# Attention with an arccos kernel and a mixture of experts: VectorE takes over 512 columns of 17 half-heads, and both column sums stand ahead of the values

## The chip, the cores and the metric

One core of a Trainium2 chip. The time is that of one execution on the device in microseconds. The engines are TensorE (PE, with its weight loads PEld), VectorE (DVE), ScalarE (ACT), GpSimd (POOL) and SyncE (SP), which issues most DMAs.

## What is computed

Cut to what matters (x is 2 x 2048 x 256, 16 heads of 16, float32):

```python
x = x + attn(layernorm(x))          # then x = x + moe(layernorm(x))

# attn, for each batch and head, q and k normalised to length 1
cos = q @ k.T                                            # 2048 x 2048
score = (1 + arccos(clip(cos, -1 + 1e-7, 1 - 1e-7))) ** -3.2
n_r, n_c = score.sum(-1), score.sum(-2)
k_t = score / n_r[:, None] / n_c[None, :]
out = (k_t / k_t.sum(-1, keepdims=True)) @ v             # then the output projection

# moe: softmax over 16 experts plus a bias, the best 2, each D x D with a bias,
#      and the mean of 2 shared experts; u + routed + shared
```

## The kernel before

**Half-heads.** The two batches have 32 heads; each is worked on as two half-heads, n = 4k + m with k = 0 to 15 (a pass) and m = 0 to 3. A half-head is 8 tiles of 128 keys by 2048 queries, held in X[:, m % 2]. It goes through this chain:

- TensorE computes the cosines twice, once for clip and once for mult (L1053).
- VectorE's clip (L1233) brings them into X, two instructions of 1024 columns per tile. GpSimd squares them (L1520).
- ScalarE takes Ln (L1604) and Sigmoid (L1615, four pieces of two tiles); VectorE's mult (L1247) multiplies the result by the cosines; ScalarE takes Arctan (L1623, pieces of tiles 0 to 3, 4 to 5, 6 to 7), a second Ln (L1631) and Exp (L1651, two pieces of four tiles; L1647 where Exp adds up its own rows).
- For the first 512 columns of tile 0 (WIDTH) the last three of these steps are left out: GpSimd does them with a power series (L1524 to L1551).
- VectorE adds up the scores of each piece (the sum, L1259; none for the second piece of m = 0 and 3 in the tail), and scales v by the result (the value, L1263 and L1272). TensorE then adds 8 tiles of score times value (the adds, L1079, 64 instructions).

**Emissions.** Every engine's program is a loop over n. In emission n VectorE does, in this order: sum and value of n for piece 0, then for piece 1; mult of n + 1; every second time a copy of the result (L1478); side work; clips of n + 2. TensorE does the cosines for mult's first tile, the adds of n, the cosines for mult's other tiles, those for the clips, and side work. ScalarE does the second Ln and Exp of n, then Ln, Sigmoid and Arctan of n + 1. So the first Arctan of n + 1 needs mult's first four tiles, and those behind the first need the adds of n.

**Stages.** The side work differs. From k = 0, m = 3 to the end of k = 4 (stage "weights") it prepares tokens and expert weights: token_raw and weights (L1439, L1442, L1453) stand between the two sums, token_norms (L1393 to L1415) behind the second value. Passes 5 to 7 have none. Passes 8 to 15 (stage "tail") run the mixture of experts for the first batch: a residual in m = 0 (L1293 to L1302), a normalisation in m = 1 (L1309 to L1325), the choice of experts in m = 2 (side_choose, L1335 to L1349), and in m = 2 and 3 the gathers (L1361), one scalar_tensor_tensor of 256 columns per expert, two behind each clip tile. Behind the last half-head a last block scales the result of the last heads (L1954 to L1967) and runs projection and experts for the second batch.

Of the kernel before, what the change touches and what calls it, by code (L numbers as in the profile page):

```python
# [5 lines left out]
def pre_ln_arccos_attention_moe_kernel(nc, x, w_qkv, b_qkv, w_out, b_out, centroids, expert_biases,  # L6
# [39 lines left out]
    POWER_STEPS = 2 + 3 * PAIRS  # L46

# [16 lines left out]
    with ctx:  # L64
# [573 lines left out]
        power_ok = sem("power_ok")  # L638
        score_ok = sem("score_ok")
# [240 lines left out]

        def ends(k, m):

            return isinstance(k, int) and 4 * k + m == NB - 1

        with nc.Block() as block:
            @block.sync
            def _(sp):
# [89 lines left out]
                def emit(k, m, beside):  # L977
# [36 lines left out]
                    else:  # L1014
                        head = 2 * k + m // 2
                        hold(sp, sum_ok, head + 1)
                        sp.dma_start(head_out[bass.ds(head, 1)].rearrange("o j r s -> (o j r) s"),
                                     evac[:, :]).then_inc(head_stored, 16)
                        if ends(k, m):

                            for dst, row in sum_rows:
                                for own, q in sum_halves:
                                    sp.dma_start(dst[own + 4 * (H - 1):own + 4 * H, :], evac[row:P:32, q]).then_inc(t_sums, 16)
                            sp.dma_start(raw[P - HD:P, KC - 1, :], evac[0:HD, :]).then_inc(raw_in, 16)
# [24 lines left out]
            def _(pe):  # L1049
# [127 lines left out]
                def emit(k, m, beside):  # L1177
# [18 lines left out]
                    if beside == "tail" and not starts(k, m) and not ends(k, m):  # L1196
                        side_work(k, m)
# [27 lines left out]
            def _(dve):  # L1225
# [23 lines left out]
                def values(k, m, piece, beside):  # L1249
# [6 lines left out]
                    elif not ends(k, m):  # L1256
                        if a == 0 and powered(k, m):
                            hold(dve, power_ok, n)
                        nc.vector.reduce_sum(ncol[:, a:b], X[:, m % 2, a:b, :], AX.X).then_inc(sums_ok, 1)  # L1259
                        dve.wait_ge(sums_ok, n * len(EXP_PIECES) + piece + 1)  # L1260
# [195 lines left out]
                def emit(k, m, beside):  # L1456
# [5 lines left out]
                    for piece in range(len(LAST_PIECES if ends(k, m) else EXP_PIECES)):  # L1462
                        values(k, m, piece, beside)
                        if piece == 0 and owed(k, m, beside):
                            before = (k, m - 1) if m else (k - 1, 3)
                            token_raw(*before)
                            weights(*before)
                    if beside == "weights":
                        token_norms(k, m)
                    if has(k, m + 1):  # L1470
# [8 lines left out]
                    if beside == "tail" and not starts(k, m):  # L1479
                        if m == 0:  # L1480
                            steps[0] = SCALE_STEPS + (k - SIDE) * PAIR_STEPS
                        side_work(k, m)
# [111 lines left out]
            def _(act):  # L1594
# [22 lines left out]
                def angles(k, m):  # L1617

                    n = 4 * k + m
                    for a, b in ATAN_PIECES:  # L1620
                        act.wait_ge(cos_ok, mults(n, b - 1))
                        own = rest_of(k, m, a, b)
                        nc.scalar.activation(own, own, ACT.Arctan).then_inc(atan_ok, 1)  # L1623

                def scores(k, m, beside):
# [4 lines left out]
                    own = rest_of(k, m, 0, BT)  # L1630
# [11 lines left out]
                    for piece, (a, b) in enumerate(EXP_PIECES):  # L1642
# [7 lines left out]
                        own = rest_of(k, m, a, b)  # L1650
                        nc.scalar.activation(own, own, ACT.Exp, scale=POWER).then_inc(score_ok, 1)  # L1651

                def emit(k, m, beside):
# [10 lines left out]
                    if has(k, m + 1):  # L1664
                        logs(k, m + 1)
                        halves(k, m + 1)
                        angles(k, m + 1)
# [33 lines left out]
                angles(0, 0)  # L1701
                periods(act, emit)

# [27 lines left out]
        with nc.Block() as block:  # L1731
# [36 lines left out]
            def _(sp):  # L1768
# [17 lines left out]
                sp.wait_ge(scale_ok, 1)  # L1786
# [32 lines left out]
            def _(pe):  # L1819
# [8 lines left out]
                pe.wait_ge(t_in, NC * 16)  # L1828
# [51 lines left out]
                pe.wait_ge(attn_ok, G)  # L1880
                u_rows(0, 0)
                logits(0, 0)

# [236 lines left out]
```

## Time and profile before

| | us |
|---|---|
| median of 3 runs | 5073.23 (5072.58 to 5076.3) |
| the profiled execution | 5075.29 |
| its span, first to last instruction | 5073.1 |
| busy: ScalarE | 4710.3 (93%) |
| busy: VectorE | 4132.7 (81%) |
| busy: GpSimd | 3291.8 (65%) |
| busy: TensorE | 2972.2 (59%) |

Busy times are sums over the whole span. Which engine is waited for differs from stage to stage, so the stages have to be read one by one, in the timelines of the engines: each line there is one or more like instructions in a row, with the idle time of the engine ahead of them in brackets and what ended it.

### The profile page before, as it was taken

The page shows a single profiled execution, that of the slowest core. Times are in us where ns is not written, and L with a number is a line of the kernel's source. Part 1 is how long each engine was busy: PE and PEld are TensorE (multiplying, and loading weights), DVE is VectorE, ACT ScalarE, POOL GpSimd, SP SyncE. Part 2 cuts the span into 40 slices and gives each one's busy share as a digit, 9 for nine tenths or more (in the row PEclk, how much of TensorE's full clock was granted, in tenths as well). Part 3 has the DMA queues.
Part 4 walks back from the last instruction along what each step waited for, and adds up shares of the span by engine and source line. Part 5 has one row for each costly group of instructions (what it writes and reads, how often), then busy time and mean ns, then how long its engine had stood idle before and what let it go on. Part 6 is the DMA issues. An engine that isn't in the chain of part 4 may idle for free.

```text
span 5073.1 us, 39588 instructions
## 1 busy us (share of the span) xinstructions
PE 2972.2 (59%) x10488; PEld 808.5 (16%) x10622; DVE 4132.7 (81%) x4298; ACT 4710.3 (93%) x1261; POOL 3291.8 (65%) x1980
## 2 busy tenths in 40 slices
PE   5555545555555455565555656565655566466799
PEld 3001111111111000000011111111111111121344
DVE  5778898898889778777788787878888797878577
ACT  4999999999999999999999999999999999999521
POOL 3467777877787767666776677666766676667000
PEclk8667887887788766756678778697968778786899
DMA  2000000000000000000010001010100101010200
GB/s 94 5 7 22 23 26 27 23 29 18 29 23 25 30 11 11 11 7 6 13 30 31 32 27 38 10 46 10 48 17 26 37 27 37 7 49 2 85 33 13
DMA packets 98905, 132.71 MB, mean 26 GB/s; under 512 B 37095, under 2 KB 74614, under 8 KB 98743
## 3 DMA queue, kind: packets, MB, share of 16 engines
q1 hardware_dynamic: 97167, 127.55, 8.0%
q0 software_dynamic: 576, 2.10, 0.1%
q10 hardware_dynamic: 1000, 1.31, 0.1%
q8 instruction: 51, 0.84, 0.1%
q14 instruction: 111, 0.91, 0.1%
HBM read 98.82 MB, written 31.98 MB: 26 GB/s over the span
## 4 chain that ended last, share of the span: by engine, by line
ACT 56%; issue 17%; DVE 16%; PE 7%; DVEq 0%; DMA 0%; ACTq 0%; SPq 0%
ACT X L1631 15%; ACT X L1623 11%; ACT X L1615 9%; ACT X L1604 8%; ACT X L1651 8%; DVE ncol L1259 6%; DVE X L1247 4%; PE psum L1871 3%; ACT X L1647 2%; DVE X L1233 1%; ACT L1615 1%; PE psum L1079 1%; PE psum L1053 1%; PE psum L1094 1%; ACT L1628 1%
## 5 line engine op out<-in xcount | busy, mean ns | idle before, releaser
L1053 PE MATMUL psum<-stacks 128*128 128x512 bf16 x3962 | 1536.2, 477 | 909.5 <-DVE X L1247 490.5
L1520 POOL TENSOR_TENSOR X<-X 128x2048 f32<-128x2048 f32 x504 | 1797.4, 3601 | 101.3 <-DVE X L1233 101.3
L1247 DVE TENSOR_TENSOR X<-psum,X 128x1024 f32<-128x1024 f32 x1024 | 1180.7, 1217 | 324.8 <-ACT X L1615 312.4
L1079 PE MATMUL psum<-X,vp 128*32 128x512 f32 x4096 | 674.7, 822 | 1039.0 <-DVE vp L1272 1039.0
L1233 DVE TENSOR_SCALAR X<-psum 128x1024 f32<-128x1024 f32 x1024 | 1194.5, 1218 | 62.0 <-PE psum L1053 31.0
L1259 DVE TENSOR_REDUCE ncol<-X 128x4 f32<-128x8192 f32 x111 | 963.5, 8680 | 276.4 <-ACT X L1651 250.5
L1615 ACT ACTIVATE X<-X 128x4096 f32<-128x4096 f32 x256 | 904.9, 3606 | 0.7
L1623 ACT ACTIVATE X<-X 128x4096 f32<-128x4096 f32 (+2 forms) x192 | 871.7, 4603 | 28.2 <-DVE X L1247 28.1
L1604 ACT ACTIVATE X<-X,consts 128x10240 f32<-128x10240 f32 x126 | 889.7, 7108 | 0.0
L1631 ACT ACTIVATE X<-X,consts 128x15872 f32<-128x15872 f32 (+1 forms) x64 | 866.4, 13537 | 0.8
L1651 ACT ACTIVATE X<-X 128x7680 f32<-128x7680 f32 (+1 forms) x111 | 748.7, 6785 | 2.0
L1053 PEld LDWEIGHTS psum<-stacks 128*128 128x128 bf16 x4096 | 255.2, 102 | 2218.3 <-DVE X L1247 1159.4
L1532 POOL TENSOR_TENSOR square_t<-X 128x512 f32<-128x512 f32 x62 | 64.5, 1040 | 819.0 <-DVE X L1247 819.0
L1541 POOL TENSOR_TENSOR series<-series,square_t 128x512 f32<-128x512 f32 x372 | 475.6, 1279 | 67.0 <-POOL series L1545 55.3
L1545 POOL TENSOR_TENSOR series<-series,pair 128x512 f32<-128x512 f32 x372 | 475.5, 1278 | 31.3 <-POOL series L1541 11.4
L1079 PEld LDWEIGHTS psum<-X,vp 128*32 128x32 f32 x4096 | 155.3, 145 | 1535.1 <-DVE vp L1272 858.8
L1094 PE MATMUL psum<-V,u_t 128*128 128x512 f32 (+1 forms) x576 | 268.8, 597 | 4.4 <-DVE rows L1361 4.4
L1524 POOL TENSOR_SCALAR pair<-X 128x512 f32<-128x512 f32 x372 | 232.4, 625 | 31.1
L1871 PE MATMUL psum<-X 128*128 128x512 f32 (+1 forms) x576 | 245.5, 577 | 0.5 <-DVE X L2054 0.5
L1559 POOL CAST V<-V 128x512 bf16<-128x512 f32 x16 | 9.8, 610 | 240.7 <-DVE V L1410 240.7
L2054 DVE SCALAR_TENSOR_TENSOR X<-psum,X 128x256 f32<-128x256 f32 x240 | 104.2, 478 | 58.1 <-PE psum L1871 54.0
L1361 DVE SCALAR_TENSOR_TENSOR rows<-psum,gate,rows 128x256 f32<-128x256 f32 x256 | 122.9, 480 | 23.8 <-PE psum L1094 19.3
(213 smaller groups left out, 2029.1 us busy)
## 6 DMA issues: line engine op xcount, KB each, us to landing
V<-expert_w SPq DMA_DIRECT2D x64, 512.0 KB, 3.5
stacks<-qk_parts SPq DMA_DIRECT2D x256, 64.0 KB
stacks<-qk_parts SPq DMA_DIRECT2D x62, 192.0 KB
head_out<-evac SPq DMA_DIRECT2D x32, 256.0 KB, 2.0
qk_parts<-V SPq DMA_DIRECT2D x192, 32.0 KB, 1.6
qk_parts<-X SPq DMA_DIRECT2D x42, 128.0 KB, 2.0
expert_w<-u_t SPq DMA_DIRECT2D x17, 256.0 KB, 2.6
rows<-in_L_ffn_Wr_dram SPq DMA_DIRECT2D x16, 256.0 KB, 2.9
```

Source lines behind the costliest of these rows:

```text
L1053: return nc.tensor.matmul(dst, stacks[:, 1, buf, keys:keys + P], stacks[:, 0, buf, q0:q0 + n], start=True, stop=True)
L1079: mm = nc.tensor.matmul(ps_sum[32 * j:32 * j + 32, :], vp[:, i, :], X[:, m % 2, i, j * 512:(j + 1) * 512], start=(m % 2 == 0 and i == 0), ...
L1233: nc.vector.tensor_scalar(X[:, m % 2, i, j * CW:(j + 1) * CW], ps_cos[j % 2], -CLIP, CLIP, ALU.max, ALU.min).then_inc(cos_ok, 1)
L1247: nc.vector.tensor_tensor(part, ps_cos[j % 2], part, ALU.mult).then_inc(cos_ok, 1)
L1259: nc.vector.reduce_sum(ncol[:, a:b], X[:, m % 2, a:b, :], AX.X).then_inc(sums_ok, 1)
L1520: nc.gpsimd.tensor_tensor(own, own, own, ALU.mult).then_inc(square_ok, 1)
L1541: nc.gpsimd.tensor_tensor(series[:, :], series[:, :], square_t[:, :], ALU.mult).then_inc(series_ok, 1)
L1604: nc.scalar.activation(own, own, ACT.Ln, bias=one_c, scale=-1.0).then_inc(log_ok, 1)
L1615: nc.scalar.activation(own, own, ACT.Sigmoid, scale=-0.5).then_inc(half_ok, 1)
L1623: nc.scalar.activation(own, own, ACT.Arctan).then_inc(atan_ok, 1)
L1631: nc.scalar.activation(own, own, ACT.Ln, bias=theta_c, scale=-2.0).then_inc(log2_ok, 1)
L1651: nc.scalar.activation(own, own, ACT.Exp, scale=POWER).then_inc(score_ok, 1)
```

## The change

1. Stage "weights": token_raw and weights go ahead of the sums. In all stages both sums stand together, and both values behind them (values now wait for both sums). The sums' lines are then L1297, the values' L1307 and L1316.
2. In 17 half-heads (m = 1, 2, 3 of passes 5 to 7; m = 1 of passes 8 to 15) ScalarE's Arctan, second Ln and Exp leave out 512 columns more, and VectorE does these with a polynomial by Horner's rule: 15 operations of 512 columns, the running value in PSUM, two behind each clip tile of the emission before. Their sum waits for the last of them.
3. For k = 15, m = 2 the choice of experts goes ahead of mult on VectorE, and on TensorE ahead of the cosines for mult.
4. The last result's four DMA issues are split between SyncE and ScalarE's queue. In the last block the scales are computed in two halves, TensorE's products of the second half behind the first projection, and three of four products of scaled come behind the first normalisation.

```diff
+    HORNER_STEPS = len(HALF_POWER) + 1
+        def doubled(k, m, beside):
+            if beside == "":
+                return m in (1, 2, 3) and not (isinstance(k, int) and k == 0)
+            return beside == "tail" and m == 1
-        def rest_of(k, m, a, b):
-            skip = WIDTH if a == 0 and powered(k, m) else 0
+        def rest_of(k, m, a, b, beside):
+            skip = WIDTH * (powered(k, m) + doubled(k, m, beside)) if a == 0 else 0
...
+        def chosen_early(k, m):
+            return isinstance(k, int) and k == LAST and m == 2
+        def last_sums(engine, a):
+            own, q = sum_halves[a]
+            for dst, row in sum_rows:
+                engine.dma_start(dst[own + 4 * (H - 1):own + 4 * H, :], evac[row:P:32, q]).then_inc(t_sums, 16)
...
+                def horner(k, m, beside, s):
+                    own, done = X[:, m % 2, 0, WIDTH:2 * WIDTH], horner_ok[beside]
+                    if s:
+                        dve.wait_ge(done, (horned(k, m, beside) - 1) * HORNER_STEPS + s)
+                    if s == 0:
+                        nc.vector.tensor_scalar(ps_misc, own, HALF_POWER[-1], None, ALU.mult).then_inc(done, 1)
+                    elif s < HORNER_STEPS - 2:
+                        nc.vector.scalar_tensor_tensor(ps_misc, ps_misc, HALF_POWER[-1 - s], own, ALU.add, ALU.mult
+                                                       ).then_inc(done, 1)
+                    elif s == HORNER_STEPS - 2:
+                        nc.vector.tensor_scalar(own, ps_misc, HALF_POWER[0], None, ALU.add).then_inc(done, 1)
+                    else:
+                        nc.vector.scalar_tensor_tensor(own, ps_misc, HALF_POWER[0], own, ALU.add, ALU.mult
+                                                       ).then_inc(done, 1)
...
-                    for piece in range(len(LAST_PIECES if ends(k, m) else EXP_PIECES)):
-                        values(k, m, piece, beside)
-                        if piece == 0 and owed(k, m, beside):
-                            before = (k, m - 1) if m else (k - 1, 3)
-                            token_raw(*before)
-                            weights(*before)
+                    if owed(k, m, beside):
+                        before = (k, m - 1) if m else (k - 1, 3)
+                        token_raw(*before)
+                        weights(*before)
...
+                        for piece in range(len(EXP_PIECES)):
+                            sums(k, m, piece, beside)
+                        for piece in range(len(EXP_PIECES)):
+                            values(k, m, piece, beside)
...
+                    if chosen_early(k, m):
+                        side_work(k, m)
...
                     for i in range(BT):
                         if has(k, m + 2):
                             clip(k, m + 2, i)
+                        if has(k, m + 1) and doubled(k, m + 1, beside):
+                            for s in range(2 * i, min(2 * i + 2, HORNER_STEPS)):
+                                horner(k, m + 1, beside, s)
...
                 pe.wait_ge(scale_ok, 1)
                 for c in range(KC):
-                    for a in range(2):
-                        mm = nc.tensor.matmul(ps_scale[c][:, a * 256:(a + 1) * 256], sel[:, 2 * c + a, :], scl,
-                                              start=True, stop=True)
+                    mm = nc.tensor.matmul(ps_scale[c][:, 0:P], sel[:, 2 * c, :], scl[:, 0:P], start=True, stop=True)
+                mm.then_inc(sb_ps, 1)
...
-                for j in range(G):
-                    scaled(0, j)
+                scales(slice(0, P))
+                scaled(0, 0)
+                scales(slice(P, 256))
                 residual(0, 0)
                 centred(0, 0)
+                for j in range(1, G):
+                    scaled(0, j)
```

The first place is VectorE in the stage "weights", from the clips of one emission to the sums of the next (k = 1, m = 0). L1439, L1442 and L1453 are the copies of token_raw and weights, L1259 the sums, L1263 and L1272 the values. Before:

```order
L1233 TENSOR_SCALAR X<-psum 128x1024 x6
L1446 TENSOR_TENSOR rows2<-rows2,u2_t 128x512
L1259 TENSOR_REDUCE ncol<-X 128x4
L1263 RECIPROCAL vp<-ncol 128x4
L1272 TENSOR_TENSOR vp<-V,vp 128x4x16
L1439 COPY V<-psum 128x512
L1442 COPY V<-psum 128x256
L1453 TENSOR_SCALAR u2_t<-psum 128x512
L1259 TENSOR_REDUCE ncol<-X 128x4
L1263 RECIPROCAL vp<-ncol 128x4
L1272 TENSOR_TENSOR vp<-V,vp 128x4x16
```

After, with the same operations as L1483, L1486, L1497 (copies), L1297 (sums), L1307 and L1316 (values):

```order
L1253 TENSOR_SCALAR X<-psum 128x1024 x6
L1490 TENSOR_TENSOR rows2<-rows2,u2_t 128x512
L1483 COPY V<-psum 128x512
L1486 COPY V<-psum 128x256
L1497 TENSOR_SCALAR u2_t<-psum 128x512
L1297 TENSOR_REDUCE ncol<-X 128x4 x2
L1307 RECIPROCAL vp<-ncol 128x4
L1316 TENSOR_TENSOR vp<-V,vp 128x4x16
L1307 RECIPROCAL vp<-ncol 128x4
L1316 TENSOR_TENSOR vp<-V,vp 128x4x16
```

The copies moved from between the sums to ahead of them, and the first value behind the second sum.

The second place is VectorE in the tail, at the end of an emission m = 0 (k = 8): mult of m = 1, clips of m = 2, then the residual's side work and the sums of m = 1. Before:

```order
L1247 TENSOR_TENSOR X<-psum,X 128x1024 x16
L1286 SCALAR_TENSOR_TENSOR V<-V 64x512
L1287 RECIPROCAL V<-V 64x512
L1233 TENSOR_SCALAR X<-psum 128x1024 x16
L1293 TENSOR_TENSOR V<-V 128x512
L1295 TENSOR_TENSOR rows2<-psum,rows2 128x512
L1299 BN_STATS small2<-rows2 128x6 x2
```

After, from the fifth of the eight clip tiles on (the clips are L1253 there, the Horner steps L1275 to L1282):

```order
L1253 TENSOR_SCALAR X<-psum 128x1024 x2
L1277 SCALAR_TENSOR_TENSOR psum<-psum,X 128x512 x2
L1253 TENSOR_SCALAR X<-psum 128x1024 x2
L1277 SCALAR_TENSOR_TENSOR psum<-psum,X 128x512 x2
L1253 TENSOR_SCALAR X<-psum 128x1024 x2
L1277 SCALAR_TENSOR_TENSOR psum<-psum,X 128x512
L1280 TENSOR_SCALAR X<-psum 128x512
L1253 TENSOR_SCALAR X<-psum 128x1024 x2
L1282 SCALAR_TENSOR_TENSOR X<-psum,X 128x512
L1337 TENSOR_TENSOR V<-V 128x512
```

The 16 clips that stood in one row now have two Horner steps behind each tile of two, one behind the last.

## Rows read from the trace of the kernel before

**Rows 1.** Waits of ScalarE, 600 to 1650 us: total, times, longest.

```profile
ACT X L1623 <- DVE X L1247: 26.9, 15, 2.4
```

**Rows 2.** Timeline, VectorE, stage "weights": start, us, instruction, [idle before <-releaser].

```profile
1148.48 8.69 DVE L1259 TENSOR_REDUCE ncol<-X 128x4 f32<-128x8192 f32 x1 [6.78 <-ACT X L1651]
...
1157.68 2.98 DVE L1272 TENSOR_TENSOR vp<-V,vp 128x64 f32<-128x64 f32 x1 [0.18 <-DVE vp L1263]
...
1162.11 8.67 DVE L1259 TENSOR_REDUCE ncol<-X 128x4 f32<-128x8192 f32 x1
...
1177.54 18.73 DVE L1247 TENSOR_TENSOR X<-psum,X 128x1024 f32<-128x1024 f32 x16
```

**Rows 3.** Timeline of the same stretch: GpSimd's squares, TensorE's adds.

```profile
1139.19 21.39 POOL L1520 TENSOR_TENSOR X<-X 128x2048 f32<-128x2048 f32 x6
...
1160.72 5.38 PE L1079 MATMUL psum<-X,vp 128*32 128x512 f32 x32 [15.49 <-DVE vp L1272]
```

**Rows 4.** Timeline, ScalarE: Arctan in pass 6, Exp in pass 8, Arctan in pass 10.

```profile
2053.96 6.59 ACT L1623 ACTIVATE X<-X 128x7680 f32<-128x7680 f32 x1
...
2582.71 13.52 ACT L1651 ACTIVATE X<-X 128x7680 f32<-128x7680 f32 x2
...
3201.09 6.59 ACT L1623 ACTIVATE X<-X 128x7680 f32<-128x7680 f32 x1
```

**Rows 5.** Groups by shape, ScalarE, Exp: count, busy us, mean ns, idle.

```profile
L1651 ACT ACTIVATE X<-X 128x7680 f32<-128x7680 f32 x62 | 409.5, 6605 | 2.0
...
L1651 ACT ACTIVATE X<-X 128x8192 f32<-128x8192 f32 x49 | 343.6, 7013 | 0.0
```

**Rows 6.** Groups by shape, VectorE: the gather step; 512 columns in PSUM, in SBUF.

```profile
L1361 DVE SCALAR_TENSOR_TENSOR rows<-psum,gate,rows 128x256 f32<-128x256 f32 x256 | 122.9, 480 | 23.8 <-PE psum L1094 19.3
...
L451 DVE TENSOR_TENSOR psum<-psum,X 128x512 f32<-128x512 f32 x16 | 11.1, 696 | 6.5 <-PE psum L559 6.3
L1410 DVE TENSOR_TENSOR V<-V,small 128x512 f32<-128x512 f32 x16 | 11.1, 693 | 0.5
```

**Rows 7.** Timeline, VectorE, tail: gather tiles, two single sums, plain clips.

```profile
3011.60 0.99 DVE L1361 SCALAR_TENSOR_TENSOR rows<-psum,gate,rows 128x256 f32<-128x256 f32 x2
3012.90 2.36 DVE L1233 TENSOR_SCALAR X<-psum 128x1024 f32<-128x1024 f32 x2 [0.31 <-DVE rows L1361]
...
3030.82 8.69 DVE L1259 TENSOR_REDUCE ncol<-X 128x4 f32<-128x8192 f32 x1 [0.37 <-DVE rows L1361]
...
3050.31 15.93 DVE L1247 TENSOR_TENSOR X<-psum,X 128x1024 f32<-128x1024 f32 x14 [1.26 <-PE psum L1053]
...
3143.49 18.74 DVE L1233 TENSOR_SCALAR X<-psum 128x1024 f32<-128x1024 f32 x16
...
3605.90 8.69 DVE L1259 TENSOR_REDUCE ncol<-X 128x4 f32<-128x8192 f32 x1 [0.37 <-DVE rows L1361]
...
3624.58 4.62 DVE L1247 TENSOR_TENSOR X<-psum,X 128x1024 f32<-128x1024 f32 x4 [0.27 <-PE psum L1053]
```

**Rows 8.** Timeline, VectorE: first sums of passes 6, 8, 9 and 10.

```profile
2017.91 8.69 DVE L1259 TENSOR_REDUCE ncol<-X 128x4 f32<-128x8192 f32 x1 [8.18 <-ACT X L1651]
2089.29 8.69 DVE L1259 TENSOR_REDUCE ncol<-X 128x4 f32<-128x8192 f32 x1 [7.04 <-ACT X L1651]
...
2594.57 8.69 DVE L1259 TENSOR_REDUCE ncol<-X 128x4 f32<-128x8192 f32 x1
...
2876.92 8.69 DVE L1259 TENSOR_REDUCE ncol<-X 128x4 f32<-128x8192 f32 x1 [0.18 <-issue]
...
3164.59 8.69 DVE L1259 TENSOR_REDUCE ncol<-X 128x4 f32<-128x8192 f32 x1 [2.36 <-ACT X L1651]
...
3238.19 8.68 DVE L1259 TENSOR_REDUCE ncol<-X 128x4 f32<-128x8192 f32 x1
```

**Rows 9.** Timeline, VectorE and TensorE at the start of the last block.

```profile
4771.99 1.75 DVE L1955 RECIPROCAL X<-X 128x256 f32<-128x256 f32 x1
...
4773.89 3.75 PE L1825 MATMUL psum<-X 128*128 128x256 f32 x8 [9.77 <-DVE X L1955]
```

More of the change, by code:

```diff
@@ L1016, in emit @@
                         hold(sp, sum_ok, head + 1)
+                        if ends(k, m):
+                            last_sums(sp, 0)
                         sp.dma_start(head_out[bass.ds(head, 1)].rearrange("o j r s -> (o j r) s"),
                                      evac[:, :]).then_inc(head_stored, 16)
[L1019 to L1024, printed above, removed]
                     if beside == "weights":
@@ L1195, in emit @@
                         clip(k, m + 2, 0)
-                    if beside == "tail" and not starts(k, m) and not ends(k, m):
+                    if beside == "tail" and not (starts(k, m) or ends(k, m) or chosen_early(k, m)):
                         side_work(k, m)
@@ L1247, in mult, with sums @@
                         nc.vector.tensor_tensor(part, ps_cos[j % 2], part, ALU.mult).then_inc(cos_ok, 1)
-                def values(k, m, piece, beside):
+                def horner(k, m, beside, s):
[12 more added lines that the diff above has]
+                                                       ).then_inc(done, 1)
+                def sums(k, m, piece, beside):
                     n = 4 * k + m
@@ L1258, in values @@
                             hold(dve, power_ok, n)
+                            if doubled(k, m, beside):
+                                hold(dve, horner_ok[beside], horned(k, m, beside) * HORNER_STEPS)
                         nc.vector.reduce_sum(ncol[:, a:b], X[:, m % 2, a:b, :], AX.X).then_inc(sums_ok, 1)
-                        dve.wait_ge(sums_ok, n * len(EXP_PIECES) + piece + 1)
+                def values(k, m, piece, beside):
+                    n = 4 * k + m
+                    a, b = (LAST_PIECES if ends(k, m) else EXP_PIECES)[piece]
+                    if not ends(k, m):
+                        dve.wait_ge(sums_ok, (n + 1) * len(EXP_PIECES))
                     wait(dve, sum_ps, (n - 1) * BT + b)
@@ L1461, in emit @@
                         todo = []
-                    for piece in range(len(LAST_PIECES if ends(k, m) else EXP_PIECES)):
-                        values(k, m, piece, beside)
-                        if piece == 0 and owed(k, m, beside):
-                            before = (k, m - 1) if m else (k - 1, 3)
-                            token_raw(*before)
-                            weights(*before)
+                    if owed(k, m, beside):
+                        before = (k, m - 1) if m else (k - 1, 3)
+                        token_raw(*before)
+                        weights(*before)
+                    if ends(k, m):
+                        for piece in range(len(LAST_PIECES)):
+                            sums(k, m, piece, beside)
+                            values(k, m, piece, beside)
+                    else:
+                        for piece in range(len(EXP_PIECES)):
+                            sums(k, m, piece, beside)
+                        for piece in range(len(EXP_PIECES)):
+                            values(k, m, piece, beside)
                     if beside == "weights":
                         token_norms(k, m)
+                    if chosen_early(k, m):
+                        side_work(k, m)
                     if has(k, m + 1):
@@ L1621, in angles @@
                         act.wait_ge(cos_ok, mults(n, b - 1))
-                        own = rest_of(k, m, a, b)
+                        own = rest_of(k, m, a, b, beside)
                         nc.scalar.activation(own, own, ACT.Arctan).then_inc(atan_ok, 1)
@@ L1649, in scores @@
                             continue
-                        own = rest_of(k, m, a, b)
+                        own = rest_of(k, m, a, b, beside)
                         nc.scalar.activation(own, own, ACT.Exp, scale=POWER).then_inc(score_ok, 1)
@@ L1666, in emit @@
                         halves(k, m + 1)
-                        angles(k, m + 1)
+                        angles(k, m + 1, beside)
                 def first_square(i):
```

34 lines of the change are left out of this document (24 added, 10 removed).

## The prediction

> **What bounds the kernel now.** I read the page's busy line first (in the table above: ScalarE is the busiest engine by far), then the waits of ScalarE, then the timelines of ScalarE and VectorE beside each other. ScalarE's work is the chain Ln, Sigmoid, Arctan, Ln, Exp of 64 half-heads. It leaves that chain for one reason only: the Arctan waits for VectorE's mult, 26.9 us in 15 half-heads of the weights stage (600 to 1650 us), 1.8 each [rows 1]. Elsewhere VectorE waits for ScalarE: it stands idle ahead of the first column sum, 7 to 8 us in passes 5 to 7, 2.4 in most of the tail's m=1, 0.2 or none at its start [rows 8].
>
> The reader should see in the weights stage why mult is late [rows 2]. The first sum starts at 1148.48, then come a value whose multiply takes 2.98 (it ends when GpSimd's squares end, at 1160.58 [rows 3]), three copies, the second sum from 1162.11, the norms, and mult only at 1177.54.
>
> **One rule for everything.** After the change both sums run, then both values, then all 64 adds of TensorE, and only behind the adds the cosines for mult's second tile. Call l the lateness of the first sum against Exp's first piece. A half-head with a single sum on VectorE shows the rest of the way: from that sum to mult's second tile 18.68 in one case and 19.49 in another, both times waiting for TensorE last [rows 7]. I take 19.05, add 8.6 for the second sum (8.69 [rows 2], less 0.1 by which neighbours overlap, see below) and 6.8 for three tiles (14 mults, seven tiles, in 15.93 [rows 7]): mult's fourth tile, which the first Arctan needs, is done 34.5 after the first sum starts (34.1 to 34.9). ScalarE is ready for that Arctan 36.05 after an on-time sum in passes 5 to 7 (2017.91 to 2053.96) and 36.5 in the tail's m=1 (3164.59 to 3201.09) [rows 4, 8]. So ScalarE stalls for l - 1.55 there, and l - 2.0 in the tail, if that is above nothing.
>
> **The change part by part.**
>
> *Order in the weights stage.* The copies move into the 6.78 us ahead of the first sum [rows 2]; what they need is there in time, since TensorE has been idle for 15.49 us at 1160.72, so since 1145.2 [rows 3]. The values come after the squares, so the 2.98 goes too. Then l is 0 and the margin 1.5: the stalls go. I take all of them, -27. If the margin is missing the gain is smaller, but even adds of the slow case leave 1.1.
>
> *What a Horner run costs VectorE.* Per half-head 15 operations of 512 columns on PSUM. No row shows this operation with immediates; a two-tensor one on PSUM of this size takes 696 ns, in SBUF 693 [rows 6]. Neighbours that need nothing of each other overlap: 14 mults take 15.93 and 4 take 4.62, so one starts 1.13 after the last and lasts 1.23, 0.1 more [rows 7]; a step that waits for nothing would follow after 0.60. Where the second needs the first, that overlap is gone: two gather steps of 256 columns take 0.99 [rows 7], 0.03 more than twice the 0.48 of the group [rows 6]. So the two steps behind a clip tile cost 0.72 + 0.60 = 1.32. Seven such pairs and the last step make 9.8. Clips in a plain stretch go at 1.17 (16 in 18.74), in the gather tiles at 1.13 (2 in 2.36) [rows 7]; that lets 0.4 of it be made good: **9.4**. All of it moves the next sum back, less the idle time ahead of it. Bounds: 8.4, if no step waits for the one before it; and 11.9, if each clip behind a pair also stands the 0.31 that it stands in the gather tiles [rows 7]. The 2.98 of [rows 2] is an SBUF pair beside GpSimd and further away, since a Horner step has only one of its tensors in SBUF; I keep it out.
>
> The Trainium skill (VectorE: DVE Perf Modes, Rules for kernel authors) advises copying PSUM data to SBUF first where many operations follow, which speaks against a running value in PSUM; its errata table has 62 cycles more for a PSUM source, an estimate of 1.0 us per run of 15 at 0.96 GHz. Here 696 against 693 shows no such difference, so by the trace nothing would be won in SBUF; by the page the sum below would come out some 12 us lower with the value there.
>
> *What it gives ScalarE.* 512 columns less in Exp are 7013 - 6605 = 408 ns [rows 5]; Arctan and the second Ln about the same, so 1.25 per half-head and 21 in 17. It also makes Exp end 1.25 earlier, which adds to l.
>
> *Passes 5 to 7.* m=1: l = 9.4 + 1.25 - 8.18 = 2.5, stall 0.9. Mult then ends later by 0.7 more than ScalarE does, so m=2: 9.4 + 1.25 - 7.04 + 0.7 = 4.3, stall 2.75; m=3, with the room of m=1: 3.15, stall 1.6 [rows 8]. Stalls of 5.25 against a gain of 3.75 per pass: +1.5, a little less where there is more room; together **+3** (from -11, no stall at all, to +13, by the slow adds and 0.5 more per run).
>
> *Tail, m=1.* In six of the eight passes I take the idle time of 3164.59, 2.36: l = 9.4 + 1.25 - 2.36 = 8.3, stall 6.3, less 1.25: +5.05 each, 30. The pass at 2876.92 has 0.18: +7.2; at 2594.57 there is none, and the sum starts 5 us behind Exp's first piece already: +12.4 [rows 4, 8]. Sum +50. In m=2 behind it VectorE is about 1 us later still; where that sum was late already, as at 3238.19, whose column sum follows a clip without idle time [rows 8], a stall of about 1 comes on top, in three passes: +3. **+53** (from +25 to +75 with the bounds above).
>
> *The end.* The choice of experts in the last pass goes ahead of mult, into time in which VectorE waits for Sigmoid; I cost it at nothing, as that wait is longer than its 3.5 us once both sums run first; without that cover it costs up to 3.5. The reciprocal's 1.75 is cut in two and 8 scale products of 3.75 us become 2 of about 0.95 [rows 9]: -0.9 - 2.8. Two of four DMA issues go to another queue, and with the choice made earlier the gathers no longer hold the last values back; I put these at -2 (no row shows them apart; -4 to 0). The six products that are put off come back later, beside other work or in part on the path. **-6** (from -8 to 0).
>
> **Sum.** -27 + 3 + 53 - 6 = +23. The profiled execution is 5075.3, its span 5073.1, the median 5073.2; on the median that gives 5096.
>
> **The rivals.**
>
> *A, faster: the step is short.* If a Horner step on 512 columns were as cheap as the gather's on 256, 0.48 [rows 6] (it takes a constant where the gather reads a column of the gate), a run would cost 7 x 0.89, 6.2. Then l in passes 5 to 7 stays below 1.55 and the whole 11 us of gain stand; in the tail the stall is 3.1 in six passes, so +1.85 each, and the other two +13 together: -27 - 11 + 24 - 6 = -20, 5053. The sign turns at a run of about 7.6 us, 0.58 per step. Against it: the 512-column rows lie near 695, in PSUM and in SBUF [rows 6].
>
> *B, no difference.* Adds at the quick case (0.4 less per stall) and steps without a wait between (1.0 less) take 1.4 from each of some 20 stalls: about 26 less, 5070, and either alone some 5078 to 5088; the case is all that ends between 5063 and 5083. For it: both lie inside the rows; against it: both must hold.
>
> *C, worse.* The 0.31 behind each pair also holds for Horner tiles: 2.5 us per run, in 17 runs, nearly all of it on the path by then: +40, 5135. For it: the gather rows; against it: there a wait of its own stands behind the pair, and here none does.
>
> *D, it doesn't do what it says in the weights stage.* Copies that must wait for TensorE now hold the sums behind them, and the 27 stay: 5123. Against it: the 15.49 of [rows 3].
>
> The Trainium skill (VectorE: DVE Perf Modes, The DRAIN you can't avoid) says that a semaphore behind each operation costs nothing extra. The 0.99 of [rows 7] disagrees by about 0.1 per step; by the page the 1.0 of B would hold by itself, 5078, and its chance is part of B's.
>
> **How the numbers follow.** Forecast 0.60, A 0.11, B 0.18, C 0.06, D 0.05. A measurement of this kernel tells about 0.2%, 10 us, from no change: faster 0.12, same 0.18, slower 0.70. The range takes the forecast with its bounds and B: 5066 to 5118; A, C and D lie outside it.
>
> **What would show it.** In the new profile: no wait of Arctan for mult between 600 and 1650; Horner operations near 0.70 with the clip tiles of those half-heads 3.6 apart; waits of Arctan for mult of about 1 to 3 us in passes 5 to 7 and 6 in the tail's m=1; ScalarE's busy time down by some 21. Horner rows of 0.5 or less, or tail stalls of under 3, would make the prediction wrong to the fast side; clip tiles 4 apart to the slow side.

## The result and the profile after

The changed kernel is slower: 5086.76 us median (5085.09 to 5090.12, 12 runs) against 5075.08 (5072.58 to 5077.75, 12 runs), ratio 1.0023 with a 95% interval of 1.0014 to 1.0032. That is +11.7; forecast were +23 and a range that holds it. The profiled executions differ by 11.3 in their spans (5073.1 and 5084.4).

Such a sum says little, since 44 us were won and 55 lost. The starts of ScalarE's second Ln cut both spans into stages. Timeline of ScalarE before (start, length, instruction), the Ln of half-heads 4, 20, 32 and 63:

```profile
469.98 13.52 ACT L1631 ACTIVATE X<-X,consts 128x15872 f32<-128x15872 f32 x1
...
1640.61 13.53 ACT L1631 ACTIVATE X<-X,consts 128x15872 f32<-128x15872 f32 x1
...
2497.13 13.52 ACT L1631 ACTIVATE X<-X,consts 128x15872 f32<-128x15872 f32 x1
...
4726.33 13.95 ACT L1631 ACTIVATE X<-X,consts 128x16384 f32<-128x16384 f32 x1
```

The same four in the changed kernel (there L1688):

```profile
469.50 13.52 ACT L1688 ACTIVATE X<-X,consts 128x15872 f32<-128x15872 f32 x1
...
1611.58 13.53 ACT L1688 ACTIVATE X<-X,consts 128x15872 f32<-128x15872 f32 x1
...
2470.31 13.52 ACT L1688 ACTIVATE X<-X,consts 128x15872 f32<-128x15872 f32 x1
...
4752.39 13.95 ACT L1688 ACTIVATE X<-X,consts 128x16384 f32<-128x16384 f32 x1
```

Differences of neighbouring starts, after less before:

| stage (half-heads) | measured | forecast |
|---|---|---|
| ahead of it | -0.5 | 0 |
| weights (4 to 20) | -28.6 | -27 |
| passes 5 to 7 (20 to 32) | +2.2 | +3 |
| tail (32 to 63) | +52.9 | +53 |
| end (63 to the last instruction) | -14.7 | -6 |
| sum | +11.3 | +23 |

**Weights stage.** Of the 26.9 us of [rows 1] nothing is left: between 600 and 1650 us ScalarE no longer waits for mult. What [rows 2] showed reads now like this on VectorE (L1483, L1486 and L1497 are the copies, L1297 the sums, L1316 the value):

```profile
1127.82 0.69 DVE L1483 COPY V<-psum 128x512 f32<-128x512 f32 x1 [3.10 <-PE psum L1181]
...
1132.33 17.28 DVE L1297 TENSOR_REDUCE ncol<-X 128x4 f32<-128x8192 f32 x2 [2.89 <-ACT X L1708]
...
1150.13 0.23 DVE L1316 TENSOR_TENSOR vp<-V,vp 128x64 f32<-128x64 f32 x1 [0.18 <-DVE vp L1307]
```

The copies stand in what was idle time (3.10 of it they wait for TensorE themselves), the idle time that is left is 2.89 in place of 6.78, and the value takes 0.23 in place of 2.98.

**Horner steps and the tail.** One group by shape (mean ns), and VectorE at the end of m = 0 in pass 10 with the start of m = 1:

```profile
L1277 DVE SCALAR_TENSOR_TENSOR psum<-psum,X 128x512 f32<-128x512 f32 x204 | 141.7, 695 | 3.5
```

```profile
3151.87 1.42 DVE L1277 SCALAR_TENSOR_TENSOR psum<-psum,X 128x512 f32<-128x512 f32 x2
3153.20 2.35 DVE L1253 TENSOR_SCALAR X<-psum 128x1024 f32<-128x1024 f32 x2
3155.46 1.42 DVE L1277 SCALAR_TENSOR_TENSOR psum<-psum,X 128x512 f32<-128x512 f32 x2
...
3163.48 17.28 DVE L1297 TENSOR_REDUCE ncol<-X 128x4 f32<-128x8192 f32 x2
...
3182.20 2.36 DVE L1267 TENSOR_TENSOR X<-psum,X 128x1024 f32<-128x1024 f32 x2
3191.79 15.93 DVE L1267 TENSOR_TENSOR X<-psum,X 128x1024 f32<-128x1024 f32 x14 [7.24 <-PE psum L1071]
```

A clip tile with its pair comes every 3.59 us, of which the pair costs 1.33 (3151.87 to 3153.20); the idle time of 2.36 ahead of this half-head's first sum [rows 8] is gone. Mult's second tile now waits 7.24 for TensorE, which has all 64 adds to do behind the values. ScalarE pays for it:

```profile
3198.70 13.62 ACT L1680 ACTIVATE X<-X 128x7680 f32<-128x7680 f32 x3 [7.06 <-DVE X L1267]
```

From 1610 to 2460 us, and from there to 4754, the waits of ScalarE (total, times, longest) are:

```profile
ACT X L1680 <- DVE X L1267: 12.6, 8, 2.0
```

```profile
ACT X L1680 <- DVE X L1267: 54.4, 10, 7.2
ACT small L1715 <- DVE small L1346: 10.1, 1, 10.1
```

These 64.5 us in the tail, less 10 that eight half-heads save ScalarE and 1.2 that it waited before, leave 53.3 of stalls, close to the 52.9.

**The end.** Chain of the work that ended last, changed kernel (start, us, what):

```profile
4766.37 13.37 ACT X L1696 x14
...
4779.98 0.22 DVE vp L1316
...
4780.24 3.69 PE psum L1097 x32
...
4783.95 0.70 DVE evac L1531
...
4789.56 0.30 DVE X L2021
...
4790.99 1.21 PE psum L1884 x4
```

And the same stretch before:

```profile
4723.20 30.68 PE psum L1094 x68
...
4757.05 7.12 PE psum L1079 x64
4764.19 0.70 DVE evac L1478
...
4771.53 0.44 DVE X L1954
4771.99 1.76 DVE X L1955
...
4773.89 3.77 PE psum L1825 x8
...
4780.54 0.44 DVE X L1978
```

Before, 68 gather products of the experts led to the last values, and then 64 adds were still to do. After, Exp leads to them, half of the adds are done by then, and 32 follow. The first residual (L1978 before, L2046 after) stands in VectorE's timeline of the changed kernel at

```profile
4795.01 0.42 DVE L2046 TENSOR_TENSOR X<-psum,X 128x256 f32<-128x256 f32 x1 [1.05 <-PE psum L1900]
```

So the 14.7 fall into four parts:

- From the Ln of half-head 63 to the copy of the last result (L1531, before L1478) it is 31.6 us in place of 37.9: 6.3.
- From there to the first operation on the landed sums (L2021, before L1954) it is 5.6 in place of 7.3: 1.7.
- From there to the first residual it is 5.45 in place of 9.01: 3.6. TensorE was granted 0.50 of its full clock there, its lower level (1.2 GHz), in both kernels.
- Behind the residual it is 289.44 in place of 292.58: 3.1. In the first 20 us of it TensorE was granted 0.84, and 0.70 before.

### The profile page after: what moved, and what is told of

Its sections match the earlier page's. It is cut to its first block, busy times and chain, and to the rows that moved or that the text cites. A ratio compares the mean times of both kernels' runs of the same rounds, so it can differ in the third digit from the quotient of the medians.

```text
span 5084.4 us, 40064 instructions
## 1 busy us (share of the span) xinstructions
PE 2760.0 (54%) x10492; PEld 785.8 (15%) x10626; DVE 4186.5 (82%) x4555; ACT 4689.1 (92%) x1261; POOL 3292.9 (65%) x1980
## 4 chain that ended last, share of the span: by engine, by line
ACT 50%; issue 20%; DVE 17%; PE 8%; DVEq 1%; DMA 0%; ACTq 0%; SPq 0%
ACT X L1688 12%; ACT X L1661 9%; ACT X L1680 9%; ACT X L1672 9%; ACT X L1708 7%; DVE X L1267 6%; DVE X L1253 4%; PE psum L1097 3%; DVE ncol L1297 3%; PE psum L1935 3%; ACT X L1704 1%; ACT L1672 1%; DVE psum L1277 1%; DVE rows L1405 1%; ACT L1685 1%
## 5 line engine op out<-in xcount | busy, mean ns | idle before, releaser
L1071 PE MATMUL psum<-stacks 128*128 128x512 bf16 x3962 | 1425.0, 447 | 1056.7 <-DVE X L1267 516.7
L1253 DVE TENSOR_SCALAR X<-psum 128x1024 f32<-128x1024 f32 x1024 | 1195.5, 1217 | 57.7 <-PE psum L1071 28.7
L1097 PE MATMUL psum<-X,vp 128*32 128x512 f32 x4096 | 589.4, 740 | 1138.0 <-DVE vp L1316 1138.0
L1297 DVE TENSOR_REDUCE ncol<-X 128x4 f32<-128x8192 f32 x111 | 959.7, 8681 | 147.6 <-ACT X L1708 120.6
L1688 ACT ACTIVATE X<-X,consts 128x15872 f32<-128x15872 f32 (+2 forms) x64 | 859.1, 13424 | 0.8
L1708 ACT ACTIVATE X<-X 128x7680 f32<-128x7680 f32 (+2 forms) x111 | 741.4, 6720 | 2.0
L1602 POOL TENSOR_TENSOR series<-series,pair 128x512 f32<-128x512 f32 x372 | 475.0, 1277 | 31.2 <-POOL series L1598 11.4
L1097 PEld LDWEIGHTS psum<-X,vp 128*32 128x32 f32 x4096 | 144.2, 133 | 1566.1 <-DVE vp L1316 855.5
L1277 DVE SCALAR_TENSOR_TENSOR psum<-psum,X 128x512 f32<-128x512 f32 x204 | 141.7, 695 | 3.5
```

What stands on the lines that cost most here:

```text
L1071: return nc.tensor.matmul(dst, stacks[:, 1, buf, keys:keys + P], stacks[:, 0, buf, q0:q0 + n], start=True, stop=True)
L1097: mm = nc.tensor.matmul(ps_sum[32 * j:32 * j + 32, :], vp[:, i, :], X[:, m % 2, i, j * 512:(j + 1) * 512], start=(m % 2 == 0 and i == 0), ...
L1253: nc.vector.tensor_scalar(X[:, m % 2, i, j * CW:(j + 1) * CW], ps_cos[j % 2], -CLIP, CLIP, ALU.max, ALU.min).then_inc(cos_ok, 1)
L1688: nc.scalar.activation(own, own, ACT.Ln, bias=theta_c, scale=-2.0).then_inc(log2_ok, 1)
```

## The experiments

Theory: a stall of Arctan is the lateness of VectorE's first sum less a fixed slack. The new order of the sums takes slack away by putting all adds behind both sums; the Horner steps make the sum late; so the two halves of the change work against each other wherever they meet. Rivals: the order alone costs the tail its time; the Horner steps cost their time in any order; the end's gain is TensorE's clock. The stages of every run, in us against before, cut as above, from the one profiled execution of each:

| run | weights | passes 5 to 7 | tail | end | span |
|---|---|---|---|---|---|
| changed kernel | -28.6 | +2.2 | +52.9 | -14.7 | +11.3 |
| no Horner steps | -28.5 | 0.0 | +2.7 | -12.1 | -38.3 |
| old order outside weights | -28.3 | -11.4 | +26.8 | -12.0 | -25.8 |
| old order, Horner in 5 to 7 | -28.3 | -11.4 | +3.6 | -7.7 | -44.3 |
| choice late | -28.3 | +3.0 | +53.4 | -4.7 | +22.7 |
| 8 steps | -28.5 | -11.5 | +15.2 | -13.8 | -38.9 |
| running value in SBUF | -28.5 | +206.6 | +231.5 | -12.2 | +397.0 |
| scales in one piece | -28.5 | +3.2 | +52.9 | -7.8 | +20.5 |
| best of the stages | -28.5 | -11.5 | +0.2 | -13.0 | -53.5 |
| copies ahead alone | -22.4 | 0.0 | +1.1 | -16.5 | -39.5 |
| values behind alone | -23.8 | +0.2 | +3.2 | -14.7 | -35.3 |

(The rest of a span, up to 1.6, lies ahead of half-head 4.)

All runs but "choice late" and "scales in one piece" have the changed kernel's code behind the Ln of half-head 63, and yet their ends gain from 7.7 to 16.5. Three things differ. Up to the copy of the last result it is 31.6 in most, but 33.9 in runs 3 and 6, whose 64 adds stand behind the gathers and take 8.7 at a granted clock of 0.81 (in run 1 they take 7.15 at 1.00). The sums take 4.1 to 7.9 from there to the first operation on them, and that operation 0.3 to 2.4. Behind the first residual it is 288.0 to 291.7: the two shortest (runs 8 and 9) had 0.96 of TensorE's full clock in the first 20 us, the two longest (runs 1 and 3) 0.81 and 0.80.

So a few us at the end of a single execution are no measure of an edit unless the chain shows where they lie. The rival on the clock falls for the third of the four parts above, and for most of the first, as run 4 gives back 5.7 of its 6.3; for the 3.1 behind the residual it stays open.

**1. Without Horner steps.**

```diff
         def doubled(k, m, beside):
-            if beside == "":
-                return m in (1, 2, 3) and not (isinstance(k, int) and k == 0)
-            return beside == "tail" and m == 1
+            return False
```

> The change without its Horner part: ScalarE does the 512 columns of all 17 half-heads itself, everything else stays (both sums first, copies ahead, early choice, new end). Theory: the tail loses its 53 us to the Horner steps, because both sums and all adds now stand between them and mult. Then Arctan waits for mult in k = 8, m = 1 alone (about 3.5 us); against before -28.6 in the weights stage, 0 in passes 5 to 7, +2 in the tail, -15 at the end: about -41, 5034. Rival: the order of the sums alone costs the tail half of it (the adds stand later, TensorE is slower there): then stalls of 3 us stay in m = 1 and the time is about 5060.

Measured: 5037.3 against 5076.0 in the same runs, ratio 0.9924 (0.9907 to 0.9940). The waits of ScalarE from 600 to 4690 us:

```profile
ACT X L1678 <- DVE X L1265: 4.0, 4, 2.3
```

2.3 of it is k = 8, m = 1. So the order costs the tail next to nothing by itself, and the rival falls; the Horner steps behind this order cost it 50.

**2. The old order outside the weights stage**

```diff
-                    if ends(k, m):
-                        for piece in range(len(LAST_PIECES)):
+                    if not (beside == "weights" or owed(k, m, beside)):
+                        for piece in range(len(LAST_PIECES if ends(k, m) else EXP_PIECES)):
                             sums(k, m, piece, beside)
                             values(k, m, piece, beside)
```

(each value then waits for its own sum).

> The change with the old order of sum, value, sum, value outside the weights stage; the Horner steps stay in all 17 half-heads. Theory: the two parts of the change work against each other; with the first value between the sums the first 32 adds lie beside the second sum, and mult's second tile can follow some 23.4 us after the first sum instead of 28.3. Passes 5 to 7 then have no stall (-11), the tail's m = 1 stalls by 2 instead of 7 (+1 each with ScalarE's gain), k = 8 some 8: about -28.6 - 11 + 15 - 15 = -40, 5035. Rival: the Horner steps cost what they cost VectorE in whatever order: no change against the changed kernel, 5085 to 5090.

Measured: 5047.6 against 5076.0, 0.9942 (0.9925 to 0.9958), by 39 faster than the changed kernel with the same Horner steps. In passes 5 to 7 the rival falls: they keep ScalarE's whole gain. In the tail about half of it stands: the Horner steps still cost some 23 there (+26.8, against +3.6 without them in run 3), and +15 was expected. Waits from 2700 to 4600 us are

```profile
ACT X L1681 <- DVE X L1267: 21.2, 9, 3.5
```

3.5 in five passes, and not 2; k = 8 adds 10.3 of waiting for the residual and 1.1 for mult. The Horner steps there cost more than the 1.25 they give ScalarE in either order.

**3. The old order, Horner steps in passes 5 to 7 alone.** As run 2, and:

```diff
-            return beside == "tail" and m == 1
+            return False
```

> As the run before, and the Horner steps in passes 5 to 7 alone (9 half-heads). Theory: no stall of Arctan is left anywhere; -28.6 in the weights stage, -11 in passes 5 to 7, about 0 in the tail, -15 at the end: -55, 5020, faster than both kernels. Rival (Horner costs in whatever order): passes 5 to 7 stay at +2, 5034.

Measured: 5026.6 (5020.6 to 5031.1), 0.9898 (0.9882 to 0.9915). The weights stage and passes 5 to 7 came as expected. In the tail 4.4 us of waits are left in 5 half-heads, where none was expected, and the end gained 7.7 and not 15, and differs from the changed kernel's by the things told under the table: 2.3 lie up to the copy of the last result, 2.7 in the landing of the sums and the operation behind it, 2.0 behind the residual. The four executions lie 10 us apart, and the profiled one is the slowest.

**4. The choice of experts late again.**

```diff
         def chosen_early(k, m):
-            return isinstance(k, int) and k == LAST and m == 2
+            return False
```

> The change with the choice of experts of k = 15, m = 2 back behind mult and on TensorE behind the cosines; the rest stays. Theory: of the 14.7 us that the end gained, 6.3 come from the choice, since the last gathers then end before Exp and half of the last adds are done when Exp ends; late, the gathers hold the last values back again: about +6 against the changed kernel, 5093. Rival: the end's gain is the halved scales, the split issues and TensorE's clock: no change, 5086 to 5088, and the last values still wait for Exp.

Measured: 5098.1 (5096.7 to 5099.3), against before 1.0043 (1.0026 to 1.0060); 11 above the changed kernel, 10.0 of it at the end. The chain shows the gathers back ahead of the last values, and all 64 adds behind them:

```profile
4750.32 30.41 PE psum L1112 x68
...
4783.91 7.12 PE psum L1097 x64
```

Up to the copy of the last result that is 5.7, close to the 6 expected. The other 4 are a longer landing of the sums (5.48 in place of 4.13 in the chains), a longer operation behind it (1.65 in place of 0.30) and 1.6 behind the first residual. All three also differ between kernels with the same end, so the edit is not shown to be their cause.

**5. Eight Horner steps in place of 15** (part of the polynomial is left out).

```diff
-    HORNER_STEPS = len(HALF_POWER) + 1
+    HORNER_STEPS = 8
```

> The changed kernel with 8 Horner steps in place of 15 (part of the polynomial is left out, so the scores of these columns are others). It tells whether the stall is the lateness of the first sum less a fixed slack. Theory: the run takes 4.6 us less, so in the tail's m = 1 the first sum is late by some 3.9 in place of 8.4 and Arctan stalls 2.6 in place of 7.16, a drop as large as the run's; passes 5 to 7 lose their stalls and gain the whole 11. In sum -28.6 - 11 + 20 - 15 = -35 against before, 5041. Rival: the stall comes from something other than the length of the run (TensorE's adds, a queue): the stalls stay at 6 to 7.

Measured: 5036.1, one execution. Waits from 2700 to 4700 us, to be set beside 48.8 in 8 in the same passes of the changed kernel:

```profile
ACT X L1680 <- DVE X L1267: 17.8, 9, 2.8
```

In m = 1 the stall is 1.4 to 2.8 in place of about 7.1, as the run is 4.6 shorter (23.61 in place of 28.25 from the first clip to the sum in pass 11). From pass to pass the stall falls by 2.8 to 5.8, on average by 4.7: it follows the length of the run, about one to one.

**6. The running value in SBUF.**

```diff
+        horner_t = sb("horner_t", [P, WIDTH], fp32)
...
-                        nc.vector.tensor_scalar(ps_misc, own, HALF_POWER[-1], None, ALU.mult).then_inc(done, 1)
+                        nc.vector.tensor_scalar(horner_t[:, :], own, HALF_POWER[-1], None, ALU.mult).then_inc(done, 1)
```

(and so in the other steps).

> The changed kernel with the running value of the Horner steps in SBUF in place of PSUM; all else stays. By the page of the Trainium skill (VectorE: DVE Perf Modes, errata table) a step is 65 ns shorter, 1.0 per run: 12 us less than the changed kernel, 5075. By the rows 696 (PSUM) and 693 (SBUF): no difference, 5087. Third: the multiply of the values, an SBUF pair, took 2.98 in place of 0.23 while GpSimd's squares ran, and the Horner steps stand beside the squares of the same clips; then a step takes 1.5 to 3 us, a run 10 to 30 us more, and the time is 5200 or above.

Measured: 5472.6, one execution, 386 more than the changed kernel, as the third forecast had it. A step takes 2307 ns on average, the shortest 673:

```profile
L1278 DVE SCALAR_TENSOR_TENSOR horner_t<-horner_t,X 128x512 f32<-128x512 f32 x204 | 470.6, 2307 | 3.5
```

VectorE's pairs beside GpSimd's squares of the same stretch:

```profile
2132.84 4.68 DVE L1278 SCALAR_TENSOR_TENSOR horner_t<-horner_t,X 128x512 f32<-128x512 f32 x2
...
2139.71 4.68 DVE L1278 SCALAR_TENSOR_TENSOR horner_t<-horner_t,X 128x512 f32<-128x512 f32 x2
```

```profile
2132.99 3.98 POOL L1578 TENSOR_TENSOR X<-X 128x2048 f32<-128x2048 f32 x1 [2.89 <-DVE X L1254]
...
2139.86 3.98 POOL L1578 TENSOR_TENSOR X<-X 128x2048 f32<-128x2048 f32 x1 [2.89 <-DVE X L1254]
```

The first step of a pair lasts as long as the square beside it (4.0), the second 0.7, and the squares come apart by 6.87, since each needs the next clip. The Trainium skill (SBUF — State Buffer, Who interferes with whom) says that a VectorE instruction with two SBUF inputs and a GpSimd instruction that reads SBUF share a port pair and one blocks the other in full; the trace agrees with 2307 against 695 ns. The Trainium skill's rule (VectorE: DVE Perf Modes, Rules for kernel authors) that favours SBUF where many operations follow does not hold here, beside a busy GpSimd.

**7. The scales in one piece.**

```diff
-                scales(slice(0, P))
-                scaled(0, 0)
-                scales(slice(P, 256))
+                scales(slice(0, P))
+                scales(slice(P, 256))
+                for j in range(G):
+                    scaled(0, j)
                 residual(0, 0)
                 centred(0, 0)
-                for j in range(1, G):
-                    scaled(0, j)
```

(on TensorE all eight products stand ahead of the first projection).

> The changed kernel with the last block's scales in one piece again: both halves of the reciprocal and all eight products ahead of the first projection, all four products of scaled ahead of the first residual; early choice and split DMA issues stay. Theory: from the landing of the sums to the first residual the changed kernel takes 5.45 us where before took 9.0; this gives 3.5 of it back: the time from the second Ln of the last half-head to the end goes from 332 to about 335. Rival: the products that were put off had cost as much later on: 332.

Measured: 5095.6, one execution; the end takes 339.0 in place of 332.1. The 7.0 are twice what was expected. 4.0 lie up to the first residual, close to the 3.5 expected: the chain here has

```profile
4792.14 0.30 DVE X L2021
...
4801.60 0.44 DVE X L2046
```

which makes 9.46 in place of the changed kernel's 5.45. Of the other 3, 0.3 is a longer landing of the sums, and 2.6 come behind the residual. Busy times by stretch (us, each engine's busy us and count, then the granted clock) for the 20 us behind it, changed kernel and this one:

```profile
4795.01:4815.01 20.00, 16.90 (x50) 9.10 (x50) 13.12 (x48) 6.04 (x12) 0.12 (x1) 0.84 0.19 63
```

```profile
4801.60:4821.60 20.00, 14.66 (x32) 7.68 (x33) 10.49 (x38) 5.85 (x10) 0.00 (x0) 0.69 0.19 61
```

0.84 against 0.69 of the full clock: the products that were put off are work for TensorE at the start of this stretch, and it got its faster level (2.4 GHz) sooner. The other runs agree: every kernel that puts these products off had 0.80 to 0.96 there and took 288.0 to 291.7 behind the residual; the two that don't, before and this one, had 0.70 and 0.69 and took 292.6 and 292.1. So putting them off went with 0.4 to 4.6 us in single executions; that the clock is the whole of this is not shown.

**8. The best of each stage**: both sums first in the weights stage and the tail (but not in k = 8, m = 1), the old order with Horner steps in passes 5 to 7, none in the tail.

```diff
-                    if ends(k, m):
-                        for piece in range(len(LAST_PIECES)):
+                    late = beside == "tail" and isinstance(k, int) and k == SIDE and m == 1
+                    if ends(k, m) or late or not (beside != "" or owed(k, m, beside)):
+                        for piece in range(len(LAST_PIECES if ends(k, m) else EXP_PIECES)):
                             sums(k, m, piece, beside)
                             values(k, m, piece, beside)
```

> What the runs so far point to: both sums first in the weights stage and the tail (sum, value, sum, value in k = 8, m = 1 alone), the old order and the Horner steps in passes 5 to 7, no Horner steps in the tail, early choice and new end. Theory: each stage takes its better row of the two runs without Horner steps in the tail: -28.4 - 11.3 + 0 - 12 - 0.5 = -52 against before, 5023, some 4 to 8 faster than the run with the old order in the tail. Rival: these two differ by TensorE's clock at the end alone (-7.7 against -12.1), which a program doesn't choose: the same, 5027.

Measured: 5021.4 (5017.8 to 5022.8) against 5074.4 (5071.8 to 5075.7), ratio 0.9895 (0.9878 to 0.9912), 53 us faster than before and 65 than the changed kernel. Between 600 and 4690 us ScalarE waits for mult

```profile
ACT X L1684 <- DVE X L1267: 1.6, 3, 0.7
```

and that is all. Whether it beats run 3 is open, as their times overlap.

**9 and 10. Which half of the new order ends the stalls of the weights stage.** Both without Horner steps. In 9 the copies stay ahead of the sums and the old order stands everywhere. In 10 the copies go back:

```diff
                         for piece in range(len(EXP_PIECES)):
                             sums(k, m, piece, beside)
+                            if piece == 0 and owed(k, m, beside):
+                                before = (k, m - 1) if m else (k - 1, 3)
+                                token_raw(*before)
+                                weights(*before)
                         for piece in range(len(EXP_PIECES)):
                             values(k, m, piece, beside)
```

> Which half of the new order ends the stalls of the weights stage. The changed kernel without Horner steps and with the old order sum, value, sum, value everywhere; the three copies stay ahead of the first sum. Theory: the copies give 1.5 us back, the multiply of the first value keeps its 2.98 beside GpSimd's squares, so mult starts some 28 us after Exp's first piece and Arctan still stalls by 0.8: weights stage -17 in place of -28.5, whole kernel about 5046. Rival: the copies were the whole cause: no stall, -28.5, 5035.

> The other half: without Horner steps, both values behind both sums as in the change, but the three copies back between the two sums. Theory: the value's 2.98 shrinks to 0.23 and mult can start with Sigmoid's first piece, but sums, values and adds all end 1.5 later, and with some 29.2 to 29.8 from the first sum to mult's second tile Arctan stalls by 0 to 0.6: weights stage -28 to -19, whole kernel 5035 to 5044. Rival: both halves are needed: 1.5 of stall stays, -6, 5057.

Measured: 5035.6 and 5040.2, one execution each. Waits of Arctan for mult from 500 to 1650 us, run 9, then run 10:

```profile
ACT X L1678 <- DVE X L1265: 5.0, 9, 1.1
```

```profile
ACT X L1678 <- DVE X L1265: 2.4, 12, 0.4
```

Either half alone takes away most of the 28.6 (22.4 and 23.8), so neither was the whole cause, and the two don't add up. That fits their sizes: the stalls were 1.8 each on average [rows 1], and VectorE is ready about 1.5 us sooner without the copies and 2.75 sooner with the short value [rows 2], so each alone covers most of a stall. By the weights stage run 9 lies between its two forecasts, run 10 inside its first; run 9's whole time came to its rival's 5035 as its end gained 16.5.

## Why the prediction was right, and where it was not

**Weights stage: right.** -28.6 against -27; idle time, values and waits moved as said, and rival D (the copies held up by TensorE) didn't come: the copies do wait 3.10 for TensorE, but start 4.5 us ahead of the sum, which waits 2.89 more for Exp.

**The Horner run: right.** 695 ns per step for 0.70, a pair 1.33 for 1.32, clip tiles 3.59 apart for 3.6. Two dependent steps last 1.42, no less than twice one, so the overlap that independent neighbours have is lost, as the gather rows had it. Rival A's short step and rival C's gap of 0.31 are not in the trace.

**Passes 5 to 7: right.** +2.2 against +3, stalls of 12.6 where 15.75 were reckoned. They are spread otherwise than said: in passes 6 and 7 m = 1 stalls by 1.3 to 1.4 (put at 0.9) and m = 2 by 2.0 (put at 2.75).

**The tail: right in its sum, partly by luck.** From the first sum to the stalled Arctan it is 35.2 (3163.48 to 3198.70) and not 34.5, a little past the 34.9 that the slow case of [rows 7] allowed: mult's second tile starts 28.3 after the first sum, where 27.65 was reckoned. That made the stall of m = 1 about 7.1 and not 6.3, in five passes of six. Against it, the +3 for m = 2 didn't come at all: by ScalarE's stall the next sum was early enough. In m = 2 an old stall of 1.03 went (pass 12) and one of 1.00 came (the last pass), -0.3 in all passes together. The pass at 2876.92, put at +7.2 for its missing idle time, cost 6.0: in the changed profile VectorE waits 2.7 for TensorE ahead of its clips, where it had waited 4.8 before, so the room that [rows 8] didn't show was there. In k = 8 the total is nearly right, stalls of 14.3 where 13.65 stood behind the +12.4, but 10.1 of them are not mult: ScalarE waits for the residual of the side work, which the Horner steps push back too, and only then 4.2 for mult. That wait was no term of the forecast.

**The end: wrong in size.** The term was -6 and is -14.7. The scales, put at -3.7, made 3.6 up to the first residual (the 8 products of 3.77 became 4 of 1.21, and not 2 of about 0.95). The part "the gathers no longer hold the last values back; I put these at -2", together with the queue's share, is the one that was mis-sized: it measured 8.0, of which 6.3 lie up to the copy of the last result. The choice doesn't only take a wait away. With the gathers done before Exp, half of the adds (7.12 for 64 before, 3.69 for the 32 that are left) leave the path; run 4 gave 5.7 of this back. Behind the residual, where the forecast let time come back, 3.1 more went, beside a higher granted clock. These 8.7 too much at the end are three quarters of the 11.7 by which the span's forecast missed; the rest is 1.6 more in the weights stage, 0.8 in passes 5 to 7, 0.5 ahead of half-head 4 and 0.1 in the tail.

**Chances.** The measured +11.7 is just past the bound of 10 between no change and slower; 0.70 stood on that side. It is nearer to the 5083 that bounds rival B than to the forecast's 5096, but by none of B's two reasons: the steps did wait for each other (1.42 for two), and the adds were slow and not quick. The end's mis-sized term brought it there.

## What to carry to other kernels

A faster engine on one side and a later engine on the other meet at one wait: before moving work to an engine "with idle time", count the time from its next deadline to the wait at the end of that chain, in the order that the same change puts it in. Here, in passes 5 to 7, the new order alone cost nothing and the Horner steps in the old order gained 11.4; together they cost 2.2, because the order spent the slack that the new work needed. In the tail they cost 2.7 and some 23 alone, and 52.9 together. Read a change with several parts stage by stage: +11.7 was -28.6, +2.2, +52.9 and -14.7, and picking the better of the orders, and of Horner steps or none, for each gave -53.

## What the runs showed that was not expected

A running value in SBUF in place of PSUM cost 386 us: the first step of a pair lasted as long as one of GpSimd's squares (2307 against 695 ns on average, run 6). The equal rows of [rows 6] could not show this: at the one with its values in SBUF (L1410) GpSimd stood idle, as its next operation waits for that result. The value's multiply of 2.98 in [rows 2] had been the row to read; the prediction named it and set it aside for the PSUM value, rightly, as 695 shows.
